# Causal mask of query tiles 2 and 3: from a TensorE matmul per head into VectorE's row maximum

### What is the reference?

```python
h = layernorm(x, gamma1, beta1)
Q, K, V = h @ Wq + bq, h @ Wk + bk, h @ Wv + bv           # split into 16 heads of 32
scores = jnp.einsum('bhqd,bhkd->bhqk', Q, K) / np.sqrt(32)
scores = jnp.where(tril, scores, -jnp.inf)                # causal
ctx = jnp.einsum('bhqk,bhkd->bhqd', softmax(scores), V)
x1 = x + ctx @ Wo + bo
x2 = x1 + gelu(layernorm(x1, gamma2, beta2) @ W1 + b1) @ W2 + b2
return x + gate[:, None, None] * (x2 - x)
```

### What was edited?

For query tiles 2 and 3 (one head in a group) the score matmul now closes its accumulation by itself and the mask matmul is gone. VectorE's `tensor_reduce` (maximum) becomes a `tensor_tensor_reduce`: it adds a bf16 mask as wide as the row to the scores, writes the sum back to the same PSUM bank, and gives the row maximum. Tiles 0 and 1 keep their mask matmuls. The mask tile grows from 128 to 512 columns (zeros ahead of the triangle); to make room, small tiles of the setup become parts of `out_sb` or of one tile `small`.

```diff
-        mask = sb("mask", [P, P], BF16)
+        mask_wide = sb("mask_wide", [P, T], BF16)
+        mask = mask_wide[:, T - P:T]
...
+                if heads == 1:
+                    dt, j = divmod(h0, HPT)
+                    pe.matmul(score_ps[g % 2][:, 0:width], stacks[0:PARTS * DH, 0, j, dt, qt * P:(qt + 1) * P],
+                              stacks[0:PARTS * DH, 1, j, dt, 0:width], start=True, stop=True,
+                              skip_group_check=True).then_inc(scored, 1)
+                    return
                 for a in range(heads):
...
                 dve.wait_ge(scored, NG * i + g + 1)
+                if heads == 1:
+                    row = score_ps[g % 2][:, 0:width]
+                    dve.tensor_tensor_reduce(row, row, mask_wide[:, T - width:T], 1.0, LOWEST, ALU.add, ALU.max,
+                                             rmax[:, g % 2, 0:1]).then_inc(maxed, 1)
+                    return
                 dve.tensor_reduce(rmax[:, g % 2, 0:heads], ps, AX_X, ALU.max).then_inc(maxed, 1)
```

More of the change, by code:

```diff
@@ L38 @@
 MASKED = -1e30
+LOWEST = -3e38
 COLS, LATE, CONSTS = 2, 9, 9
@@ L197, in build @@
         st6, mv = sb("st6", [P, 2, 6]), sb("mv", [P, 2, 2])
-        veps, rstd = sb("veps", [P, 2]), sb("rstd", [P, 2])
         gates, gates_f = sb("gates", [P, B]), sb("gates_f", [P, B])
-        gate_now, gate_before = sb("gate_now", [P, 1]), sb("gate_before", [P, 1])
+        small = sb("small", [P, 16])
+        gate_now, gate_before = small[:, 0:1], small[:, 1:2]
         gam1, bet1 = sb("gam1", [P, DK]), sb("bet1", [P, DK])
@@ L204, in build @@
         bs_qk = sb("bs_qk", [P, 2, DK])
[L205 to L209, removed]
+        setup = out_sb[:, P:]
+        sq_w = setup[:, 0:16].rearrange("p (m k) -> p m k", m=4)
+        sq_f = setup[:, 16:24].rearrange("p (m k) -> p m k", m=2)
+        red = setup[:, 24:32].rearrange("p (m k) -> p m k", m=2)
+        sq_b, stat, pw = setup[:, 32:48], setup[:, 48:54], setup[:, 54:60]
+        scale = sb("scale", [P, 6])
+        veps, rstd, c_eps, pad = small[:, 2:4], small[:, 4:6], small[:, 6:7], small[:, 7:8]
+        c_half = sb("c_half", [P, 6])
         gs = sb("gs", [P, 4, DK])
         exp_scale, exp_wide, log_p = sb("exp_scale", [P, 1]), sb("exp_wide", [P, TT]), sb("log_p", [P, TT])
-        co, cf, inv_s1, prod = sb("co", [P, 1]), sb("cf", [P, 1]), sb("inv_s1", [P, 1]), sb("prod", [P, 3])
+        co, cf, inv_s1, prod = small[:, 10:11], small[:, 11:12], small[:, 12:13], small[:, 13:16]
         score_ps = [bank("score0"), bank("score1")]
@@ L331, in _ @@
             pool.memset(c_half[:], -0.5).then_inc(consts_made, 1)
-            pool.memset(c_eps[:], EPS).then_inc(consts_made, 1)
+            pool.memset(c_eps, EPS).then_inc(consts_made, 1)
             pool.memset(ones, 1.0).then_inc(consts_made, 1)
             pool.memset(ident[:], 0.0).then_inc(consts_made, 1)
-            pool.memset(mask[:], 0.0).then_inc(consts_made, 1)
+            pool.memset(mask_wide[:], 0.0).then_inc(consts_made, 1)
             pool.memset(ident_b[:], 0.0).then_inc(consts_made, 1)
@@ L341, in _ @@
                                pattern=[[-1, P]], channel_multiplier=1).then_inc(consts_made, 1)
-            pool.affine_select(out=mask[:], in_=mask[:], compare_op=ALU.is_ge, fill=MASKED, base=0,
+            pool.affine_select(out=mask, in_=mask, compare_op=ALU.is_ge, fill=MASKED, base=0,
                                pattern=[[-1, P]], channel_multiplier=1).then_inc(consts_made, 1)
@@ L347, in inverse_std @@
                 pool.wait_ge(row_stats, n)
-                pool.tensor_tensor(veps[:, which:which + 1], mv[:, which, 1:2], c_eps[:],
+                pool.tensor_tensor(veps[:, which:which + 1], mv[:, which, 1:2], c_eps,
                                    ALU.add).then_inc(row_veps, 1)
@@ L457, in feed_1 @@
                     act.activation(probs[:, j % 2], hidden_bank(j)[:], ACT.Gelu, bias=b_1[:, j:j + 1],
-                                   scale=inv_s1[:]).then_inc(gelu_done, 1)
+                                   scale=inv_s1).then_inc(gelu_done, 1)
             def exps(i, g, first):
@@ L711, in scores @@
                               skip_group_check=True)
-                    last = pe.matmul(score_ps[g % 2][:, a * width + qt * P:(a + 1) * width], ident_b[:], mask[:],
+                    last = pe.matmul(score_ps[g % 2][:, a * width + qt * P:(a + 1) * width], ident_b[:], mask,
                                      start=False, stop=True, skip_group_check=True)
@@ L876, in row_statistics @@
                 dve.wait_ge(row_aux, n)
-                dve.memset(pad[:], 0.0)
+                dve.memset(pad, 0.0)
                 dve.bn_aggr(mv[:, which], st6[:, which]).then_inc(row_stats, 1)
@@ L952, in attention_rows @@
                 dve.wait_ge(wo_filled, TT * i + t + 1)
-                dve.scalar_tensor_tensor(att[:], ps[:], co[:], bo_row[:], ALU.mult,
+                dve.scalar_tensor_tensor(att[:], ps[:], co, bo_row[:], ALU.mult,
                                          ALU.add).then_inc(att_ready, 1)
@@ L958, in base_rows @@
                 dve.wait_ge(attb_ready, TT * i + t + 1)
-                dve.scalar_tensor_tensor(base[:, t], att[:], gate_now[:], base[:, t], ALU.mult,
+                dve.scalar_tensor_tensor(base[:, t], att[:], gate_now, base[:, t], ALU.mult,
                                          ALU.add).then_inc(base_ready, 1)
@@ L965, in output_rows @@
                 dve.wait_ge(stored, 16 * (TT * f + t + 1))
-                dve.scalar_tensor_tensor(out_sb[:], ff_ps[:], gate_before[:], base[:, t], ALU.mult,
+                dve.scalar_tensor_tensor(out_sb[:], ff_ps[:], gate_before, base[:, t], ALU.mult,
                                          ALU.add).then_inc(out_ready, 1)
@@ L973, in ff_setup @@
                     link(dve.tensor_tensor(b_1[:], b_1[:], ff_ps[:, 0:FJ], ALU.add))
-                    link(dve.tensor_tensor(sq_b[:], b_1[:], b_1[:], ALU.mult))
-                    link(dve.tensor_reduce(red[:, 0, 0:1], sq_b[:], AX_X, ALU.add))
+                    link(dve.tensor_tensor(sq_b, b_1[:], b_1[:], ALU.mult))
+                    link(dve.tensor_reduce(red[:, 0, 0:1], sq_b, AX_X, ALU.add))
                     dve.wait_ge(squared, SPLITS + DK)
@@ L990, in ff_setup @@
                     if k == 4:
-                        link(dve.reciprocal(inv_s1[:], scale[:, 4:5]))
+                        link(dve.reciprocal(inv_s1, scale[:, 4:5]))
                         dve.tensor_scalar(gs[:, 3], gam2[:], scale[:, 4:5], None, ALU.mult).then_inc(scaled, 1)
                     else:
-                        dve.memset(pad[:], 0.0).then_inc(stored, 16)
+                        dve.memset(pad, 0.0).then_inc(stored, 16)
                         link(dve.tensor_tensor(prod[:, 2:3], scale[:, 4:5], scale[:, 5:6], ALU.mult))
-                        dve.reciprocal(cf[:], prod[:, 2:3]).then_inc(out_ready, 1)
+                        dve.reciprocal(cf, prod[:, 2:3]).then_inc(out_ready, 1)
                         dve.wait_ge(out_ready, 1)
-                        dve.tensor_scalar(gates_f[:], gates[:], cf[:], None, ALU.mult).then_inc(scaled, 1)
+                        dve.tensor_scalar(gates_f[:], gates[:], cf, None, ALU.mult).then_inc(scaled, 1)
                 if s in SPLIT_1:
@@ L1095, in _ @@
             link(dve.tensor_tensor(prod[:, 1:2], scale[:, 2:3], scale[:, 3:4], ALU.mult))
-            dve.reciprocal(co[:], prod[:, 1:2])
+            dve.reciprocal(co, prod[:, 1:2])
             link(dve.reciprocal(exp_scale[:], prod[:, 0:1]))
@@ L1103, in _ @@
                     split_low(m, k)
-            dve.tensor_copy(gate_now[:], gates[:, 0:1]).then_inc(gate_set, 1)
+            dve.tensor_copy(gate_now, gates[:, 0:1]).then_inc(gate_set, 1)
             dve.wait_ge(gate_set, 1)
@@ L1111, in _ @@
                 dve.wait_ge(base_ready, TT * i)
-                dve.tensor_copy(gate_now[:], gates[:, i:i + 1]).then_inc(gate_set, 1)
+                dve.tensor_copy(gate_now, gates[:, i:i + 1]).then_inc(gate_set, 1)
                 dve.wait_ge(out_ready, TT * (i - 1) + 1)
-                dve.tensor_copy(gate_before[:], gates_f[:, i - 1:i]).then_inc(gate_set, 1)
+                dve.tensor_copy(gate_before, gates_f[:, i - 1:i]).then_inc(gate_set, 1)
                 feed_1(i - 1)
@@ L1118, in _ @@
             dve.wait_ge(out_ready, TT * (B - 1) + 1)
-            dve.tensor_copy(gate_before[:], gates_f[:, B - 1:B]).then_inc(gate_set, 1)
+            dve.tensor_copy(gate_before, gates_f[:, B - 1:B]).then_inc(gate_set, 1)
             dve.wait_ge(gate_set, 2 * B)
```

### Where does the old version spend its time?

How to read it: one execution, slowest core, us unless ns; L and a number is a source line. 1 busy time by engine, 2 the same in 40 slices (tenths; PEclk the granted TensorE clock), 3 DMA queues, 4 the chain that set the end, 5 groups by cost and what they waited for, 6 DMA issues and landing times.

```text
span 2895.4 us, 51029 instructions
## 1 busy us (share of the span) xinstructions
PE 2799.1 (97%) x19966; PEld 1605.9 (55%) x19966; DVE 1850.7 (64%) x3506; ACT 1579.6 (55%) x3619; POOL 542.0 (19%) x1816
## 2 busy tenths in 40 slices
PE   7779999999999999999999999999999999999989
PEld 5554655556465564646556465555646556464644
DVE  3684847658485674847668485775848567484762
ACT  3773736556274654737456383655727455473741
POOL 0220312203031120302113031120303112030220
PEclk9879999999999999999999999999999999999999
DMA  4302020110202011020200202011020201102000
GB/s 132 96 29 52 30 59 23 41 26 30 59 23 66 12 40 39 30 59 23 64 14 27 52 30 59 17 43 30 31 59 23 66 12 33 45 31 59 23 16 15
DMA packets 57214, 117.10 MB, mean 40 GB/s; under 512 B 15248, under 2 KB 15248, under 8 KB 56464
## 3 DMA queue, kind: packets, MB, share of 16 engines
q1 hardware_dynamic: 51296, 112.24, 14.2%
q10 hardware_dynamic: 5680, 1.60, 0.3%
HBM read 46.69 MB, written 16.78 MB: 22 GB/s over the span
## 4 chain that ended last, share of the span: by engine, by line
PE 87%; ACT 6%; DVE 5%; issue 1%; ACTq 1%; POOL 0%; POOLq 0%; DVEq 0%
PE dense L661 22%; PE dense L675 19%; PE dense L634 17%; PE trans L580 9%; PE dense L688 4%; PE score L708 4%; ACT probs L469 4%; PE value L730 3%; PE dense L580 2%; DVE rmax L935 1%; PE trans L661 1%; PE trans L688 1%; PE score L713 1%; DVE pt_lo L855 1%; PE value L733 1%
## 5 line engine op out<-in xcount | busy, mean ns | idle before, releaser
L469 ACT ACTIVATE probs<-score,nmax,exp_scale 128x512 f32<-128x512 f32 (+3 forms) x1024 | 630.9, 628 | 164.0 <-POOL nmax L371 161.7
L675 PE MATMUL dense<-w_hi,g_all 128*128 128x512 f16 x2048 | 669.0, 379 | 2.5 <-DVE out_sb L966 2.5
L935 DVE TENSOR_REDUCE rmax<-score 128x1 f32<-128x384 f32 (+3 forms) x704 | 448.6, 637 | 192.2 <-PE score L713 182.4
L368 POOL TENSOR_TENSOR umax<-log_p,rmax 128x1 f32<-128x1 f32 (+2 forms) x704 | 138.4, 197 | 1714.4 <-DVE rmax L935 1714.3
L855 DVE TENSOR_TENSOR pt_lo<-trans,pt_hi 128x512 f16<-128x512 f32 (+1 forms) x704 | 444.7, 632 | 6.5 <-ACT pt_hi L423 6.5
L423 ACT ACTIVATE pt_hi<-trans 128x512 f16<-128x512 f32 (+1 forms) x704 | 398.3, 566 | 89.3 <-PE trans L580 80.1
L580 PE MATMUL trans<-ident,probs 128*128 128x128 f32 x2560 | 409.0, 279 | 29.2 <-DVE pt_lo L855 25.8
L457 ACT ACTIVATE probs<-dense,b,inv_s 128x512 f32<-128x512 f32 x240 | 186.7, 778 | 427.7 <-PE dense L661 427.7
L675 PE MATMUL dense<-w_lo,g_all 128*128 128x512 f16 x1024 | 388.5, 379 | 0.0
L661 PE MATMUL dense<-h_hi,w_hi 128*128 128x512 f16 x960 | 365.2, 380 | 1.4 <-DVE h_lo L844 1.4
L661 PE MATMUL dense<-h_hi,w_lo 128*128 128x512 f16 x960 | 365.1, 380 | 0.0
(11 more groups left out here) (172 smaller groups left out, 4492.9 us busy)
## 6 DMA issues: line engine op xcount, KB each, us to landing
stacks<-g_all SPq DMA_DIRECT2D x384, 128.0 KB, 2.4
xn<-in_x SPq DMA_DIRECT2D x64, 256.0 KB, 3.0
out<-out_sb SPq DMA_DIRECT2D x64, 256.0 KB, 2.0
base<-in_x SPq DMA_DIRECT2D x60, 256.0 KB, 2.9
g_all<-in_L_cond_W SPq DMA_DIRECT2D x4, 2048.0 KB, 8.4
base<-in_x ACTq DMA_DIRECT2D x2, 512.0 KB, 5.5
stacks<-in_L_cond_Wq SPq DMA_DIRECT2D x1, 1024.0 KB, 8.3
stacks<-in_L_cond_Wk SPq DMA_DIRECT2D x1, 1024.0 KB, 10.8
```

The lines of the kernel that those rows point to most:

```text
L469: e = act.activation(probs[:, g % 2, a * width:(a + 1) * width], score_ps[g % 2][:, a * width:(a + 1) * width], ACT.Exp, bias=nmax[:, g % ...
L675: mm = pe.matmul(ff_ps[:], gsrc[:, j, t * P:(t + 1) * P], wsrc[:, j], start=(n == 0), stop=(n == F_MMS - 1))
L935: dve.tensor_reduce(rmax[:, g % 2, 0:heads], ps, AX_X, ALU.max).then_inc(maxed, 1)
```

### What were the times without the change?

| what | value |
|---|---|
| time, median of 3 runs | 2902.91 us (2897.2 to 2915.19) |
| profiled execution, its own time | 2897.22 us |
| its span | 2895.4 us |
| TensorE (PE) busy | 2799.1 us, 97% |
| VectorE (DVE) busy | 1850.7 us, 64% |
| ScalarE (ACT) busy | 1579.6 us, 55% |
| chain that ended last | PE 87%, ACT 6%, DVE 5% |
| mask matmuls (L713) | 1024 records, median 220 ns |
| row maxima (L935) | 704 records, 448.6 us |

### Did it help?

Run time went down by 0.72%.

The changed kernel takes 2882.53 us (median of 7 runs, 2879.7 to 2885.07) against 2901.23 us (7 runs, 2897.2 to 2915.19): ratio 0.9928, 95% interval 0.9911 to 0.9945, 18.7 us faster. The profiled execution of the kernel before (2897.22 us) was one of its quickest; in its trace the start of the launch is shorter than in most traces of the other kernels (see the experiments). Its other executions have no trace.

What follows compares the result with a forecast made beforehand. TensorE was taken to set the pace in query tiles 2 and 3, VectorE close behind; lighter-stretch gains and heavier-stretch losses cancel to within 10 us, the first sequence adds 4, giving 2910 us, with 8 chances in 10 for 2878 to 2975.

Steps and rivals of the forecast that it cites:

- the likeliest of its three cases: Whole kernel: time within 1% of the kernel before, chance 0.50, against faster by over 1% 0.10 and slower by over 1% 0.40.
- the 0.14 us that the prediction charged: VectorE's masked row maximum, query tiles 2 and 3: 0.06 us for wide inputs plus 0.08 net for the accumulator read, each step.
- TensorE sets the pace in query tiles 2 and 3 and VectorE is close behind: Two 12 us stretches of tiles 2 and 3: TensorE busy 11.89 and 11.94 us, VectorE 10.60 and 11.32.
- A mask matmul is worth 0.055 us: TensorE, tiles 2 and 3: each removed mask matmul had delayed what follows by about 0.06 us, not its 0.22 us.
- The ceiling of 28 us: All 512 removed mask matmuls at 0.055 us: 28 us gained, just under 1%, if nothing else stood in the way.
- The accumulator read costs VectorE 0.08 us net: VectorE's masked maximum probably needs a second instruction to read the accumulator; ScalarE's takes 0.19 us, partly overlapped; VectorE's put at 0.08.
- the second input 0.06: VectorE's row maximum takes 0.68 us; an operation with two wide inputs, one in PSUM, takes 0.74, so 0.06 more.
- a slack of 0.1 to 0.2 us a step: VectorE, tiles 2 and 3: idle 0.21 us of each 1.80 us step in the lighter stretch, 0.10 in the heavier.
- the heavier stretches: Tiles 2 and 3, where VectorE is busiest: 0.14 us exceeds its 0.10 us slack, so a step grows by about 0.04.
- its case to the other side: Accumulator read at its full 0.19 us or more: about 0.12 us on 512 steps, 61 us, giving 2965 us, slower by 2%.
- The first sequence would lose 4 us: First sequence, without feed-forward fillers: the 0.14 us count in full, 32 x 0.14 = 4 us.

### Why was the prediction wrong?

**The forecast was no change that matters, at 2910 us; the kernel became 0.7% faster (2882.53 against 2901.23 us, ratio 0.9928, interval 0.9911 to 0.9945).** The time lies inside the stated range of 2878 to 2975 us and in the likeliest of its three cases (within 1%), but not by the way that was forecast. The main cause: each mask matmul had held TensorE, which sets the pace of most steps, for 0.06 us, and doing the mask in VectorE's row maximum costs VectorE some 0.013 us a head, not the 0.14 us that the prediction charged. With the mask matmuls gone and the plain maximum kept (no mask in tiles 2 and 3) the kernel took 2878.77 us, 24.0 us less than the 2902.72 us of the kernel before in the same series; VectorE's new instruction takes back 3.8 us of that. With VectorE's new instruction and all mask matmuls it took 2905.88 us, ratio 1.0007 (interval 0.9995 to 1.002), no change. A step, in what follows, is the work on one head, from its score matmul to the next head's; query tiles 2 and 3 have 32 in a sequence.

- **TensorE sets the pace in query tiles 2 and 3 and VectorE is close behind: right.** 25 of 32 steps a sequence became 0.04 to 0.07 us shorter once the mask matmul was gone.
- **A mask matmul is worth 0.055 us, by the distance of starts, and not its duration of 0.22 us: right.** Steps in which TensorE never waits lost 0.06 to 0.07 us. The Trainium skill, "TensorE: Matmul & The Clock Gate", section "Wait — 56ns, not 53.3ns?", gives 56 ns from start to start for 128 columns at the higher clock; the trace agrees, at a granted clock of 1.00, with 0.06 us from the mask matmul to the next instruction.
- **The ceiling of 28 us: the size held nearly.** 24.0 us were to be had by TensorE's part alone (21.2 by the traces). The rest is lost in steps that TensorE doesn't pace, whatever VectorE's instruction is.
- **The accumulator read costs VectorE 0.08 us net, the second input 0.06, together 0.14 us a head: this step failed.** The read is there and takes 0.14 us, but the next operation starts in the same nanosecond as the read, in all 512 cases, and is itself only 5 to 6 ns longer. And the second input costs 8 ns, not 60: 610 ns from start to start for 512 columns against 602 of the plain maximum, 477 against 470 for 384. That is some 13 ns a head in place of 140. The fault was not in reading a duration: by the distance of starts the two sources give nearly the same prices. VectorE's scalar_tensor_tensor, from which the 0.06 us came, has 660 ns from start to start against the maximum's 602, and ScalarE's accumulator read delays ScalarE's next instruction by 93 ns (median of the 714 without idle time behind them). The fault was to carry over the price of another operation, and of another engine. A nearer one stood in the same trace, with two wide inputs, one of them in PSUM, at 0.68 us and 600 ns from start to start, no dearer than the plain maximum:

```profile
1562.31 0.68 DVE L855 TENSOR_TENSOR pt_lo<-trans,pt_hi 128x512 f16<-128x512 f32 x1
```

- **VectorE has a slack of 0.1 to 0.2 us a step, and a price of that order would eat the gain: right in the sum, not in its place.** With 75 ns more of VectorE's time a head (two small memsets) the changed kernel took 2899.49 us, 17.0 us more, within 0.2% of the kernel before. If the cost goes on in that proportion, 0.14 us a head are 512 x 0.14 x 0.44 = 32 us, an estimate, and the time would be 2914 us, close to the 2910 forecast. But the prediction spread the loss over all steps of the heavier stretches; in the run nine of the 31 steps inside these tiles took nearly all that their stages grew by, 0.07 to 0.16 us each, and the others hid it.
- **The sums.** The forecast's own terms give about 2903 us, not 2910: with half of the steps of each kind, 256 that gain 0.055 us and 256 that lose 0.04 nearly cancel, and the first sequence adds 4. And in its case to the other side 0.25 us against a slack of 0.16 leaves 0.09 us a step at most, 46 us, not 0.12 and 61. With the measured price in place of 0.14 us the prediction's own picture, in which all steps hide it, gives 2875 us, 8 us too little: the waits of tile 3 (below) are not in it.
- **The first sequence would lose 4 us, as nothing on TensorE fills its steps: wrong, with the price.** Its stages of tiles 2 and 3 went from 45.38 and 37.70 us to 45.16 and 37.70. With the 75 ns added they grew by 1.37 us, where counting in full would have made it 2.4.
- **Not in the prediction: the result of the maximum comes 66 ns later.** GpSimd's next instruction starts 833 ns after the masked maximum's start, not 767 (512 columns). Nearly all steps hide it, since the scores are computed a step ahead. What the new instruction takes back, 0.18 us in tile 3 a sequence, lies in a few steps, which are among the nine that have no slack on VectorE. That speaks for VectorE's 13 ns a head (512 x 0.013 x 0.44 = 3 us, an estimate) rather than the 66 ns of delay, but no run told the two apart.
- **Where tile 3's gain went, which the prediction did not have.** Tile 2 won 0.83 us a sequence, tile 3 only 0.27, with as many mask matmuls removed. Five steps of tile 3 won nothing or became longer: TensorE waits there. Its idle time before the transposes of the probabilities grew from 29.2 to 38.5 us in the whole launch, 36.5 of it (25.8 before) put down to `pt_lo`, the low part of the transposed probabilities, with which VectorE frees the transposes' bank; with the plain maximum and no mask it was 36.2 us already. The worst step is the one in which VectorE's multiply of context rows takes 1.20 us beside a GpSimd add: that step grew by 0.23 us, by 0.13 without VectorE's new instruction. TensorE got there sooner and waited longer.

Summed over the trace, behind the first score matmul, the changed kernel is 17.6 us shorter (2786.6 against 2804.2 us), which is the 18.7 us of the medians but for 1 us. The profiled spans differ by only 14.7 us, since the start of the launch was 2.9 us longer in the changed kernel's trace. It need not be the change: two kernels with the changed SBUF layout and all mask matmuls had their first score matmul at 91.2 and at 94.6 us, at granted clocks of 0.77 and 0.61 in the stretch from 61 to 76 us, and the layout alone gave a ratio of 0.9993.

### What carries over to other kernels?

Price an instruction by the distance from its start to the next start, not by its duration, and take the price from the most similar operation of the same engine that the trace has: here VectorE's subtraction of two wide tiles was such a one, and the scalar_tensor_tensor was not. An accumulator read cost VectorE 5 to 6 ns where a wide operation that doesn't need it followed; ScalarE's cost 93 ns, so the one doesn't tell the other. Work that leaves the pacing engine is worth its start-to-start time in the steps which that engine paces and nothing in the others; find those by step lengths, stage by stage, before summing. If an engine is at about 90% in such a stage, small additions there are not free, and the mean slack hides where they bite: here 75 ns a head on VectorE cost 44% of themselves, most of it in nine of 31 steps.

### What did the runs show of the hardware?

- `tensor_tensor_reduce` with an fp32 PSUM input, a bf16 SBUF input and its result written back to the same PSUM row runs at the pace of a plain maximum: 610 against 602 ns for 512 columns. Its accumulator read (0.14 us) runs beside the next wide operation, which is 5 to 6 ns longer for it; the consumer on another engine gets the maximum 66 ns later.
- ScalarE's accumulator read (0.19 us by its record) holds ScalarE's next instruction for 93 ns.
- Two one-column memsets on VectorE (59 ns each by duration) behind the masked maximum delay the next wide operation by 75 ns together (74 in three of 512 cases).
- VectorE's multiply of 128x256 fp32 elements in SBUF took 1.14 and 1.20 us while GpSimd added 128x512 fp32 elements, and 1.1 to 1.4 us in all 32 such cases of either trace. The changed kernel's timeline has the same multiply without a GpSimd add beside it, as 96 of 128 are:

```profile
1550.39 0.42 DVE L964 TENSOR_TENSOR ctx_rows<-ctx_rows,rsums 128x256 f32<-128x256 f32 x1
```

- The start of the launch differs by up to 3.4 us between the traces, in part with the granted clock of TensorE, which is at its lower level (0.50, 1.2 GHz) from 70 to 73 us in all of them, during 64 one-column fp32 matmuls or just after them. By the chains, the 64 matmuls took 8.50 us in the trace of the kernel before, 10.31 in the changed kernel's and 11.41 with the layout alone; eight fp32 matmuls ahead of them, at full clock, took 5.15, 6.53 and 5.33 us, and why these differ stays open. The stages were therefore compared behind the start.
